# A three-layer feature-crossing tower: layer 2's products in row tiles of 32, and its operand through DRAM

## What was changed

Layer 2's 16 blocks of 8 examples are made in three bursts per group (6, 6 and 4 blocks; slots 29, 69 and 109). In a block each of four row tiles of 32 partitions (2 examples x 16 d) gives 80 columns into a bank of its own: one of the u_ps ring, a_ps, z_ps and post_ps. ScalarE copies each bank whole after the burst; for the last group VectorE takes half of the copies. Layer 0's slots are moved so that a_ps and z_ps are free at the bursts. x2 goes to DRAM in five transfers and comes back regrouped in three. The diff, cut to its core:

```diff
-NARR = 8
+ROWS = 32
+RT = P // ROWS
+PAIR = BLK // RT
+BURSTS = ((0, 6), (6, 12), (12, 16))
+PIECES = ((0, 4), (4, 8), (8, 12), (12, 15), (15, 16))
...
-A_AT = -14
-Z_AT = (-10, -4, 2, 8, 13, 18, 23)
+A_AT = -8
+Z_AT = (-6, -1, 4, 8, 12, 16, 20)
...
-P2_SLOT = [29 + 4 * t for t in range(NBLK)]
-S2_SLOT, S2_PER_SLOT = 108, 1
-MLP1_SLOT = (153, 157, 161, 165)
+P2_SLOT = (29, 69, 109)
+S2_SLOT, S2_PER_SLOT = 114, 1
+MLP1_SLOT = (157, 160, 163, 166)
...
-XP_T_SLOT = (93, 105, 149, SLOTS + 25)
+XP_T_SLOT = (93, 104, 154, SLOTS + 25)
...
-LAST_HALF_SLOT, Y_SLOT, DENSE_SLOT, HALF_SLOT, BLOCKS_SLOT = 11, 21, 22, 96, 112
+Y_SLOT, DENSE_SLOT, BLOCKS_SLOT = 21, 22, 114
+PIECE_SLOT = (54, 94, 134, SLOTS + 3, SLOTS + 11)
...
-        blk = sb("blk", [P, NBLK, BLK * FX])
+        blk = sb("blk", [P, NBLK, PAIR * FX])
...
+        def burst_banks(g, w, s):
+
+            if g < GROUPS - 1:
+                return u_bank(g + 1, s, w), a_ps, z_ps, post_ps
+            return (post_ps, a_ps, z_ps, x1_ps) if w % 2 else tuple(u_ps)
...
+            def send_x2(g, k):
+
+                first, end = PIECES[k]
+                sp.wait_ge(x2_ready, g * TILES + end)
+                for arrived in x2r_in:
+                    reach(sp, arrived, 16 * (g - 1))
+                sp.dma_start(x2_rows[g % 2, :, first:end, :], x2[:, first:end, :]).then_inc(x2_out[k], 16)
+
+            def fetch_x2(g):
+                for k in range(len(PIECES)):
+                    sp.wait_ge(x2_out[k], 16 * (g + 1))
+                rows = x2_rows[g % 2].rearrange("(t b) d m -> (b d) t m", b=BLK)
+                for w, (t, end) in enumerate(BURSTS):
+                    reach(sp, p2_ready, len(BURSTS) * (g - 1) + w + 1)
+                    sp.dma_start(x2r[:, t:end, :], rows[:, t:end, :]).then_inc(x2r_in[w], 16)
...
-                    pe.matmul(banks[t % len(banks)][:, 0:BLK * FX], x2r[:, t, :], blk[:, t, :],
-                              start=True, stop=True).then_inc(p2_ready, 1)
+                    w = P2_SLOT.index(s)
+                    pe.wait_ge(x2r_in[w], 16 * (g + 1))
...
+                    if g < GROUPS - 1:
+                        bank_is_free(pe, g + 1, s, w)
+                        pe.wait_ge(z_lo_ready, CHUNKS * (QUADS * (g + 1) + w + 1))
...
+                    t, end = BURSTS[w]
+                    for k in range(end - t):
+                        for r, bank in enumerate(burst_banks(g, w, s)):
+                            rows = slice(ROWS * r, ROWS * (r + 1))
+                            last = pe.matmul(bank[:, PAIR * FX * k:PAIR * FX * (k + 1)], x2r[rows, t + k, :], blk[rows, t + k, :],
+                                             start=True, stop=True)
+                    last.then_inc(p2_ready, 1)
...
-                for t in range(NBLK):
-                    if s == P2_SLOT[t] + 1:
-                        act.wait_ge(p2_ready, NBLK * g + t + 1)
-                        act.activation(p2[:, :, BLK * t:BLK * (t + 1)],
-                                       banks[t % len(banks)][:, 0:BLK * FX].rearrange("p (b f) -> p f b", f=FX),
-                                       ACT.Copy).then_inc(p2_copied, 1)
+                for w, slot in enumerate(P2_SLOT):
+                    for r, bank in enumerate(burst_banks(g, w, slot)):
+                        if s == slot + 1 + r and (g < GROUPS - 1 or r % 2 == 0):
+                            act.wait_ge(p2_ready, len(BURSTS) * g + w + 1)
+                            copy_pairs(lambda out, x: act.activation(out, x, ACT.Copy), w, r, bank).then_inc(p2_copied, 1)
...
+            for w, slot in enumerate(P2_SLOT):
+                for r, bank in enumerate(burst_banks(GROUPS - 1, w, slot)):
+                    if r % 2:
+                        dve.wait_ge(p2_ready, len(BURSTS) * (GROUPS - 1) + w + 1)
+                        copy_pairs(dve.tensor_copy, w, r, bank).then_inc(p2_copied_dve, 1)
```

More of the change, by code:

```diff
@@ L35 @@
 ALL_QUADS = GROUPS * QUADS
-HALF = D // 2
 XW = RPC * F + 1
@@ L169, in build @@
         w0_twice = nc.dram_tensor("w0_twice", (2, F, 2 * F, M), FP32).ap()
+        x2_rows = nc.dram_tensor("x2_rows", (2, P, D, M), FP32).ap()
         x0_rows = nc.dram_tensor("x0_rows", (P, D, FX), FP32).ap()
@@ L190, in build @@
         rot_in = [sem(f"rot_in{c}") for c in range(CHUNKS)]
-        x2r_in0 = [sem("x2r_in0")]
-        x2r_in1 = [sem(f"x2r_in1_{n}") for n in range(NARR)]
+        x2_out = [sem(f"x2_out{k}") for k in range(len(PIECES))]
+        x2r_in = [sem(f"x2r_in{w}") for w in range(len(BURSTS))]
         y_out = sem("y_out")
@@ L224, in build @@
         p2_copied = sem("p2_copied")
+        p2_copied_dve = sem("p2_copied_dve")
         s2_ready = sem("s2_ready")
@@ L236, in build, with u_bank, bank_is_free, burst_before @@
         first_banks = (*u_ps, z_ps)
+        ring = []
+        for abs_slot in range(GROUPS * SLOTS):
+            ring.append((abs_slot, None))
+            if abs_slot >= SLOTS and abs_slot % SLOTS in P2_SLOT:
+                ring.append((abs_slot, P2_SLOT.index(abs_slot % SLOTS)))
+        place = {user: k for k, user in enumerate(ring)}
+        def u_bank(j, s, w=None):
+            return u_ps[place[j * SLOTS + s, w] % RING]
+        def bank_is_free(pe, j, s, w=None):
+            k = place[j * SLOTS + s, w] - RING
+            if k < 0:
+                return
+            slot, pw = ring[k]
+            pj, (pi, pu) = slot // SLOTS, divmod(slot % SLOTS, BANKS)
+            if pw is not None:
+                pe.wait_ge(p2_copied, RT * (len(BURSTS) * (pj - 1) + pw) + 1)
+            elif pu in ACT_BANKS[pi % 2]:
+                pe.wait_ge(act_part, pj * NA + features_before(True, pi, pu + 1))
+            else:
+                pe.wait_ge(dve_part, pj * ND + features_before(False, pi, pu + 1))
+        def burst_banks(g, w, s):
+            if g < GROUPS - 1:
+                return u_bank(g + 1, s, w), a_ps, z_ps, post_ps
+            return (post_ps, a_ps, z_ps, x1_ps) if w % 2 else tuple(u_ps)
+        def burst_before(n, r):
+            j, w = divmod(n - 2, QUADS)
+            return RT * (len(BURSTS) * (j - 1) + w) + r + 1 if w < len(BURSTS) and j > 0 else 0
+        def copy_pairs(copy, w, r, bank):
+            t, end = BURSTS[w]
+            n = (end - t) * PAIR * FX
+            return copy(p2[:, :, BLK * t:BLK * end].rearrange("g f (t b) -> g t b f", b=BLK)[:, :, PAIR * r:PAIR * (r + 1), :],
+                        bank[:, 0:n].rearrange("g (t b f) -> g t b f", b=PAIR, f=FX))
         block = ctx.enter_context(nc.Block())
@@ L313, in add_up @@
             eng.wait_ge(add_step, done + len(steps))
[L314 to L318, removed]
+            for k, (first, end) in enumerate(PIECES):
+                if i == first:
+                    reach(eng, x2_out[k], 16 * j)
             eng.tensor_tensor(x2[:, i, :], s[:, 0, :], s[:, left, :], ALU.add).then_inc(x2_ready, 1)
@@ L357, in rotate @@
                     sp.dma_start(x_rot[F * k:F * (k + 1), c, :], xt[r:r + F, n % 2, :]).then_inc(rot_in[c], 16)
-            def regroup(half, arrived):
-                rows = BLK * HALF
-                for t in range(NBLK):
-                    sp.dma_start(x2r[half * rows:(half + 1) * rows, t, :],
-                                 x2[BLK * t:BLK * (t + 1), half * HALF:(half + 1) * HALF, :]
-                                 ).then_inc(arrived[t * len(arrived) // NBLK], 16)
+            def send_x2(g, k):
[11 more added lines that the diff above has]
+                    sp.dma_start(x2r[:, t:end, :], rows[:, t:end, :]).then_inc(x2r_in[w], 16)
             def blocks(g):
                 xp_is_ready(sp, g)
-                reach(sp, blk_in, BLK * 2 * 16 * g)
+                reach(sp, blk_in, BLK * 16 * g)
                 sp.dma_start(x0_rows, xp[:, g % 2, :, XW - FX:XW]).then_inc(x0_rows_in, 16)
                 sp.wait_ge(x0_rows_in, 16 * (g + 1))
[L372 to L378, removed]
+                reach(sp, p2_ready, len(BURSTS) * g)
+                for b in range(BLK):
+                    sp.dma_start(blk[D * b:D * (b + 1), :, FX * (b % PAIR):FX * (b % PAIR + 1)],
+                                 x0_rows.rearrange("(t b) d f -> b d t f", b=BLK)[b]).then_inc(blk_in, 16)
             def store_y(g):
@@ L382, in store_y @@
                 sp.dma_start(y[bass.ts(g, P), :].rearrange("b n -> n b"), y_sb[:]).then_inc(y_out, 16)
[L384 to L387, removed]
             for c in range(CHUNKS):
@@ L393, in _ @@
                 for s in range(SLOTS):
-                    if s == LAST_HALF_SLOT and j > 0:
-                        last_half(j - 1)
+                    for k, slot in enumerate(PIECE_SLOT):
+                        g = j - slot // SLOTS
+                        if s == slot % SLOTS and g >= 0:
+                            send_x2(g, k)
+                            if k == len(PIECES) - 1:
+                                fetch_x2(g)
                     if s == Y_SLOT and j > 1:
@@ L400, in _ @@
```

(44 more changed lines are left out.)

## What the kernel has to compute

```python
x0 = e                                   # [1024, 39, 16]
for W in (f0, f1, f2):                   # f0: [39*39, 128], f1 and f2: [128*39, 128]
    z = einsum('bfd,bgd->bfgd', x0, xk).reshape(b, f * g, d)
    xk = einsum('bpd,pm->bmd', z, W)
    outs.append(xk)
z = sum(concatenate(outs, axis=1), axis=-1)      # [1024, 384]
h = concatenate([z, dense_ctx], axis=1)          # [1024, 400]
y = relu(relu(h @ W_top1 + b_top1) @ W_top2 + b_top2) @ W_top3
```

## The kernel as it stood

| | |
|---|---|
| time, median of 3 runs | 1340.4 us (1339.94 to 1340.47) |
| the profiled execution: its time / its span | 1341.19 us / 1339.4 us |
| TensorE busy | 1255.2 us, 94% of the span |
| VectorE busy | 1146.2 us, 86% |
| GpSimd busy | 990.8 us, 74% |
| ScalarE busy | 808.7 us, 60% |
| layer 1's passes on TensorE (L525) | 558.0 + 496.1 + 495.1 us in 3 x 1280 |
| layer 2's products on TensorE (L545) | 82.7 us in 232 recorded instructions, mean 437 ns |
| their copies on ScalarE (L673) | 52.1 us in 116, mean 449 ns |

### Its profile

The page is one execution under the profiler, slowest core; times in us unless marked ns, Lnnn a source line. Parts: engine busy times, 40 slices in busy tenths (PEclk is TensorE's granted clock), DMA queues, the critical chain, the costliest instruction groups (busy, mean ns, idle before and its releaser), DMA issues.

```text
span 1339.4 us, 22686 instructions
## 1 busy us (share of the span) xinstructions
PE 1255.2 (94%) x5973; PEld 1017.8 (76%) x5973; DVE 1146.2 (86%) x3615; ACT 808.7 (60%) x2493; POOL 990.8 (74%) x978
## 2 busy tenths in 40 slices
PE   0399999999999999999999999999999999999998
PEld 0267777767888788787888778887887878888886
DVE  4299999988889988998889988898899988899970
ACT  3156666666566755666566765667556665666543
POOL 7788788877888688886887878786888855555640
PEclk9999999999999999999999999999999999999999
DMA  8331132203222132212312132221312123120201
GB/s 254 87 88 52 32 90 56 61 19 83 61 55 52 20 87 56 63 37 46 86 43 59 25 83 59 53 57 20 88 54 62 39 44 85 40 55 25 36 1 16
DMA packets 106443, 77.89 MB, mean 58 GB/s; under 512 B 52535, under 2 KB 79161, under 8 KB 106237
## 3 DMA queue, kind: packets, MB, share of 16 engines
q1 hardware_dynamic: 95066, 71.31, 21.1%
q0 software_dynamic: 9984, 2.58, 2.1%
q10 hardware_dynamic: 1264, 2.56, 0.6%
HBM read 15.84 MB, written 5.74 MB: 16 GB/s over the span
## 4 chain that ended last, share of the span: by engine, by line
PE 75%; DVE 8%; POOL 8%; ACT 5%; issue 4%; DMA 0%; ACTq 0%; DVEq 0%; POOLq 0%
PE u_ps L525 50%; PE x_ps L500 9%; PE post_ps L553 5%; DVE parts L838 5%; PE post_ps L545 4%; POOL xg L420 4%; POOL parts L311 3%; PE post_ps L563 2%; ACT parts L728 2%; DVE z_ps L760 1%; PE post_ps L571 1%; DVE z_lo L751 1%; ACT xp L634 1%; PE post_ps L468 1%; PE u_ps L545 1%
## 5 line engine op out<-in xcount | busy, mean ns | idle before, releaser
L838 DVE SCALAR_TENSOR_TENSOR parts<-u_ps,xp,parts 128x128 f32<-128x128 f32 x2816 | 777.9, 343 | 66.8 <-PE u_ps L525 58.0
L728 ACT ACTIVATE parts<-u_ps,xp 128x128 f32<-128x128 f32 x1920 | 552.9, 373 | 385.8 <-PE u_ps L525 376.8
L311 POOL TENSOR_TENSOR parts<-parts 128x1024 f32<-128x1024 f32 x508 | 621.7, 1224 | 206.4 <-DVE parts L838 91.7
L525 PE MATMUL u_ps<-w_hi,x_hi 128*128 128x512 f32 (+1 forms) x1280 | 558.0, 436 | 9.1 <-DVE parts L838 5.5
L525 PE MATMUL u_ps<-w_hi,x_lo 128*128 128x512 f32 (+1 forms) x1280 | 496.1, 388 | 0.0
L525 PE MATMUL u_ps<-w_lo,x_hi 128*128 128x512 f32 (+1 forms) x1280 | 495.1, 387 | 0.0
L420 POOL DMA_INDIRECT xg<-tbl,ids_all x312 | 297.2, 952 | 90.5 <-issue 67.2
L525 PEld LDWEIGHTS u_ps<-w_hi,x_hi 128*128 128x128 f32 x1280 | 241.6, 189 | 76.2 <-DVE parts L838 27.3
L525 PEld LDWEIGHTS u_ps<-w_hi,x_lo 128*128 128x128 f32 x1280 | 240.2, 188 | 49.1
L525 PEld LDWEIGHTS u_ps<-w_lo,x_hi 128*128 128x128 f32 x1280 | 242.2, 189 | 39.6
L662 ACT ACTIVATE z_hi<-z_ps 117x512 fp32r<-117x512 f32 (+1 forms) x217 | 131.5, 606 | 65.9 <-DVE z_ps L760 61.8
(11 more groups left out here) (70 smaller groups left out, 586.9 us busy)
## 6 DMA issues: line engine op xcount, KB each, us to landing
x_rot<-xt SPq DMA_DIRECT2D x620, 78.0 KB
x2r<-x SPq DMA_DIRECT2D x256, 32.0 KB
xg<-tbl,ids_all POOLq DMA_INDIRECT x312
w_twice<-L_rec_f SPq DMA_DIRECT2D x4, 760.5 KB
x_rows<-xp SPq DMA_DIRECT2D x8, 320.0 KB, 3.9
blk<-x_rows SPq DMA_DIRECT2D x128, 20.0 KB
wt_sb<-W_top SPq DMA_DIRECT2D x1, 768.0 KB, 13.9
x<-w_twice SPq DMA_DIRECT2D x4, 136.5 KB
```

Of the source, the lines that this page charges most:

```text
L311: eng.tensor_tensor(s[:, to:to + count], s[:, to:to + count], s[:, of:of + count], ALU.add).then_inc(add_step, 1)
L525: last = pe.matmul(out, x1[:, q % 2, r * P:(r + 1) * P], w[:, cols], start=(k == 0), stop=(k == 2))
L728: act.activation(parts[:, i % 2, features_of(True, i, u) + k, :], u_ps[s % RING][:, k * M:(k + 1) * M], ACT.Copy, scale=xp[:, j % 2, i, f: ...
L838: dve.scalar_tensor_tensor(acc, prod, x0, acc, ALU.mult, ALU.add).then_inc(dve_part, 1)
```

## Measured

New time over old: 1.0361, so slower.

The changed kernel takes 1388.8 us (median of 4 runs, 1387.6 to 1389.6) against 1340.3 us before: ratio 1.0361, 95% interval 1.0344 to 1.0379, so 48.5 us slower. The forecast was 1316 us.

The account below looks back on a forecast made before the run. TensorE was taken to bound the steady part. 1340.4 us less 36 for row tiles, plus 10 for VectorE, plus 3 for ScalarE's copies, less 1 in the tail gave 1316 us, range 1296 to 1340.

Parts of the forecast that it names:

- TensorE bounds the steady part and its saved time comes off the end: Steady part: TensorE busy 158.1 of 160 us, so time taken from its queue shortens the kernel until VectorE is full.
- four row tiles take 0.22 us per block, 3.5 us per group, and save 5.1: Layer 2's products: 3.5 us per group instead of 8.6, saving 36 us over the seven groups that overlap layer 1.
- tiles that do not overlap: Layer 2's bursts: load-and-multiply pairs run serially, 0.54 to 0.9 us per block, kernel about 1352 us; chance of slower 0.12.
- ScalarE's four copies and the wait for the last cost 3 us in all: Behind each burst: ScalarE empties four banks and layer 2's second stage waits for the last; 3 us in all.
- VectorE, crowded in layer 0, gives back 10 us: Layer 0's products in 26 slots instead of 33 overload VectorE; 1.5 us per group, 10 us given back.
- the tail gains 1 us: Tail: longer DRAM trips, but shorter bursts and copies on two engines; 1 us gained.

## Review

### Why the prediction was wrong

The kernel became 48.5 us slower, and the main cause is two things that ScalarE does late in its program: copies of layer 2's banks that take 1.5 to 1.8 times as long per element as before, in a row behind each burst, and a stage whose new slots leave no room for ScalarE's part of it. Making the copies faster took off 20.0 us, moving the transposes and the MLP by two slots 20.2, both 39.3; spreading layer 0 as well took off 7.0 more, and the kernel then stood 2.2 us (0.2%) above the kernel before.

- *That TensorE bounds the steady part and its saved time comes off the end* was only half of it. A wait on its queue goes onto the end just as fully: 15.7 us of listed waits removed by moving slots gave 20.2 us. (After a wait the second pass of a bank starts 0.34 us behind the first instead of 0.23, which the list leaves out.) TensorE's lead over its neighbours is four banks, and an order that is tight at one slot spends it. And no run shows the saved time at the end: with all the mends the kernel was still 2.2 us above the kernel before, though its bursts free about 27 us. Read from the start of one pass to the next, waits for layer 1's banks cost 53 us in it and 17 before, so that is where the freed time went; why the banks come free no sooner is open, with VectorE busy 85% of the span.
- *That four row tiles take 0.22 us per block, 3.5 us per group, and save 5.1* was right in the mechanism: 0.22 us per block. With the delays at both ends of each burst it was 4.7 us per group against 8.6, so 3.9 us saved per group and 27 in seven, not 36. The way to be slower that was named, tiles that do not overlap, did not happen. (Its price of 1352 us went by the lower end of 0.54 to 0.9 us per block; at 0.9 the same sum gives about 1393, near the measured time for a reason that was absent.) The Trainium skill, in "TensorEngine Tiling (Array Packing)", Key Properties, says that changing the tiling mode drains TensorE; the trace agrees, and the first burst pass starts 0.32 us behind the last full one instead of 0.23.
- *That ScalarE's four copies and the wait for the last cost 3 us in all* is the step that failed. The 3 us came without a working; at the rate of the old copies (0.45 us for 320 elements) 480 elements would take below 0.7 us. They took 1.04 to 1.07 us for 480 and 0.72 to 0.82 for 320, because the new order writes one feature after the other, 512 bytes apart; with pairs of neighbouring examples innermost the same data took 0.61 to 0.65 and 0.44 to 0.49, and the kernel 20.0 us less. Waits on layer 1's banks at ScalarE went from 1.4 to 19.2 us, and the product with f2 came to wait 14.3 us for the copies. The Trainium skill, in "TensorEngine Tiling (Array Packing)", PSUM Bottleneck, says that after a fourfold gain on TensorE the copy out of PSUM can become the limit and that ScalarE and VectorE should share it. The waits here agree with the first; here one engine had it in all groups but the last, and no run tried two.
- *The late stage* is the other step that failed: it was no term of the sum at all, although the diff moves the transposes from slot 149 to 154, into the very slot whose end brings ScalarE's copy of s2_in. The kernel before with nothing but the new slots was 13.7 us slower, with 9.0 us of waits on s2_in, 6.7 on xt (4.1 before, for another stage) and 6.5 on the MLP's second relu (3.8 before).
- *That VectorE, crowded in layer 0, gives back 10 us*: waits on VectorE rose by 15 us, from 5.5 to 20.5. The crowding explains part: spreading layer 0 gave 7.0 us of time, about 5 at a like clock, and 3.0 us less of these waits. VectorE's total work was unchanged at 141 us per group, and it stood idle for TensorE more, not less (the first products of a tile waited 50.5 us for TensorE, 24.6 before), which fits a VectorE that runs dry during a burst and must then catch up; that was argued, not tested.
- *That the tail gains 1 us* missed: it is 0.5 us longer. (The old products ended 14.2 us after the regrouping began, not 13.7.) The product with f2 took 11.4 us there instead of the 9.0 of the kernel before. The clock is why. The first line is that product in the kernel before, the other two are the changed kernel's bursts and its product with f2 (stretch, length, busy time of TensorE, its weight loads, VectorE, ScalarE and GpSimd, granted clock, DMA):

```profile
1319.00:1329.00 10.00, 9.21 (x79) 8.78 (x78) 0.00 (x0) 0.83 (x3) 0.00 (x0) 1.00 0.01 2
```

```profile
1357.00:1363.70 6.70, 3.30 (x112) 3.03 (x104) 5.79 (x6) 5.79 (x6) 0.00 (x0) 0.88 0.08 19
1363.70:1375.00 11.30, 11.23 (x78) 11.22 (x78) 0.00 (x0) 0.00 (x0) 0.00 (x0) 0.77 0.01 1
```

TensorE was busy for about half of the bursts' stretch, waiting for x2's fetch and for the copies, and the granted clock of the product's is 0.77, between its levels of 1.2 and 2.4 GHz: 11.3 x 0.77 is 8.7 us, about what the product took at 1.00. With quicker copies, later transposes and layer 0 spread, the profiled execution kept the clock at 1.00, and the tail took 34.9 us instead of 39.1 before. The way through DRAM shows in TensorE's waits only once, with 1.2 us.

### What to carry to other kernels

When a change shortens an engine's work by gathering it, list for each engine behind it what it must now do in one stretch, in its program order, and compare that with the buffers' lead: here 3.9 us per group were saved on TensorE and about 6 us of new waits for ScalarE came in, an engine that is busy 64% of the time. Price a copy by its innermost stride as well as by the count of its elements: it was 1.04 or 0.61 us for the same 480. And where a diff moves slots, read each moved instruction against its producer's slot on the other engine, behind whatever else stands in that slot.

### What the runs showed of the hardware

- Four row tiles of 32 run side by side: four 80-column fp32 passes start within 0.02 us and repeat every 0.11 us.
- ScalarE's copy from PSUM depends on the order of its writes: 1.04 us for 480 fp32 elements with each write 512 bytes from the last, 0.61 us with two adjacent elements innermost, though the reads from PSUM are then the ones that jump. The Trainium skill, "SBUF — State Buffer", Door 1: The DMA port swizzle, tells of 16-byte lines that need at least two consecutive hits for full bandwidth; the two measured orders, one hit and two hits per line, agree, and so does the kernel before, whose eight adjacent elements gained nothing over two (320 elements took 0.45 us, and 0.44 to 0.49 us in pairs).
- Two waits cost more than their length: behind waits of TensorE of 1.8 and 2.1 us the granted clock was 0.50, the level of 1.2 GHz (652.1 to 655.5 and 1143.6 to 1147.0 us), and passes started 0.43 us apart instead of 0.23. Behind the other waits of the steady part it stayed at 1.00.
